# A gated cross-attention block: other unit orders at both ends, an expert mix without the copied gate row, and extra matmuls that fill TensorE's pauses

**Trace summary.** The page is one execution under the profiler, slowest core; times in us unless marked ns, Lnnn a source line. Parts: engine busy times, 40 slices in busy tenths (PEclk is TensorE's granted clock), DMA queues, the critical chain, the costliest instruction groups (busy, mean ns, idle before and its releaser), DMA issues.

```text
span 1283.6 us, 30942 instructions
## 1 busy us (share of the span) xinstructions
PE 1203.1 (94%) x12011; PEld 460.7 (36%) x12011; DVE 1060.8 (83%) x1346; ACT 1050.8 (82%) x1964; POOL 350.8 (27%) x359
## 2 busy tenths in 40 slices
PE   3698999999999999999999999999999999999877
PEld 1223333323334333343334333343334433343234
DVE  5888888879898998989898998889898899989112
ACT  1168879879998999889998899889998899889861
POOL 3461131504242043404233043413324032000100
PEclk7679989989999999999999999999999999999896
DMA  6983526454372545555462655545264655400100
GB/s 168 209 161 86 120 55 143 95 108 113 99 143 71 124 105 122 123 108 121 96 136 66 132 111 108 137 95 120 67 148 86 134 121 105 89 13 26 34 9 9
DMA packets 65587, 132.14 MB, mean 103 GB/s; under 512 B 13721, under 2 KB 40674, under 8 KB 62466
## 3 DMA queue, kind: packets, MB, share of 16 engines
q1 hardware_dynamic: 64510, 129.42, 45.8%
q10 hardware_dynamic: 932, 0.75, 0.2%
HBM read 86.59 MB, written 42.84 MB: 101 GB/s over the span
## 4 chain that ended last, share of the span: by engine, by line
PE 73%; DVE 9%; issue 6%; DMA 5%; ACT 3%; SPq 1%; POOL 1%; ACTq 0%; POOLq 0%; DVEq 0%
PE o_ps L1026 28%; PE a_ps L1008 16%; PE b_ps L990 13%; DVE run_max L1192 6%; PE a_ps L893 5%; PE a_ps L889 3%; DMA vctx<-ctx_t 3%; ACT probs L758 2%; PE a_ps L882 2%; PE b_ps L967 2%; PE b_ps L916 1%; PE a_ps L861 1%; DMA r_dram<-den 1%; ACT L773 1%; PE a_ps L873 1%
## 5 line engine op out<-in xcount | busy, mean ns | idle before, releaser
L758 ACT ACTIVATE probs<-a_ps 128x512 f32<-128x512 f32 (+1 forms) x1664 | 901.9, 595 | 121.2 <-PE a_ps L1008 106.9
L1192 DVE TENSOR_REDUCE run_max<-b_ps 128x2 f32<-128x1024 f32 x767 | 898.1, 1219 | 111.1 <-PE b_ps L990 103.2
L1026 PE MATMUL o_ps<-probs,v_op 128*32 128x256 f32 (+1 forms) x5368 | 507.5, 449 | 1.3 <-ACT probs L758 0.6
L1008 PE MATMUL a_ps<-q_op,k_op 51*128 51x256 bf16 (+1 forms) x3328 | 330.6, 277 | 18.5 <-ACT probs L758 14.6
L990 PE MATMUL b_ps<-k_op,q_op 48*128 48x512 bf16 x2046 | 316.0, 342 | 22.7 <-DVE run_max L1192 16.0
L1008 PEld LDWEIGHTS a_ps<-q_op,k_op 51*128 51x128 bf16 (+1 forms) x3328 | 108.2, 96 | 351.2 <-ACT probs L758 306.4
L1026 PEld LDWEIGHTS o_ps<-probs,v_op 128*32 128x32 f32 x5368 | 107.6, 108 | 188.0 <-issue 114.7
L990 PEld LDWEIGHTS b_ps<-k_op,q_op 48*128 48x128 bf16 x2046 | 87.2, 95 | 141.9 <-DVE run_max L1192 82.4
L653 POOL TENSOR_TENSOR k_parts<-k_t,one 128x400 bf16<-128x400 f32 (+1 forms) x60 | 51.4, 856 | 203.3 <-ACT k_t L779 202.1
L664 POOL TENSOR_TENSOR rstd_q<-rstd_q,minus_half 128x4 f32<-128x4 f32 x8 | 8.7, 1083 | 285.3 <-DVE rstd_q L1092 285.3
L893 PE MATMUL a_ps<-wv_s,vctx 128*128 128x128 f32 (+1 forms) x416 | 66.2, 301 | 5.9 <-DMA vctx<-ctx_t 4.5
(11 more groups left out here) (124 smaller groups left out, 597.8 us busy)
## 6 DMA issues: line engine op xcount, KB each, us to landing
k_op<-k_dram SPq DMA_DIRECT2D x62, 400.2 KB, 6.8
k_dram<-k_parts SPq DMA_DIRECT2D x30, 600.4 KB, 6.4
vctx<-ctx_t SPq DMA_DIRECT2D x16, 800.5 KB, 10.6
k_op<-k_dram SPq DMA_DIRECT2D x62, 200.1 KB, 7.5
kctx<-ctx_t SPq DMA_DIRECT2D x15, 800.5 KB, 4.9
o_dram<-o_s SPq DMA_DIRECT2D x30, 256.0 KB, 2.0
g_all<-g_dram SPq DMA_DIRECT2D x14, 512.0 KB, 6.4
k_dram<-k_parts SPq DMA_DIRECT2D x30, 200.1 KB, 5.8
```

The source lines that it names most:

```text
L758: act.activation(probs[0:keys, unit % PB, :], a_ps[at % AB][0:keys, :], ACT.Exp, scale=SCALE).then_inc(a_taken, 1)
L1008: last = pe.matmul(a_ps[(at + side) % AB][0:KEYS[t], SEQ * a:SEQ * a + SEQ], k_op[buf][rows, slot, 128 * t:128 * t + KEYS[t]], q_op[buf][r ...
L1026: last = pe.matmul(o_ps[32 * j:32 * j + 32, cols], v_op[s // 2 % 2][0:KEYS[t], t, GP * (s % 2) + j, :], probs[0:KEYS[t], unit % PB, cols], ...
L1192: dve.tensor_reduce(run_max[:, t, :, p, c:c + 1].rearrange("q v o -> q (v o)"), slot[:, :, :], AX.X, ALU.max).then_inc(b_taken, 1)
```

**Timings so far.**

| what | before |
|---|---|
| time, median of 3 runs (range) | 1282.12 us (1279.38 to 1286.63) |
| the profiled execution: its time, its span | 1285.7 us, 1283.6 us |
| TensorE matmul (PE) busy | 1203.1 us (94%) |
| VectorE (DVE) busy | 1060.8 us (83%) |
| ScalarE (ACT) busy | 1050.8 us (82%) |
| GpSimd (POOL) busy | 350.8 us (27%) |

**Reference program.**

```python
def _L0_xattn_ref(v, k, q, ...):
    qh = _split_heads(q @ wq_w.T + wq_b)
    kh = _split_heads(k @ wk_w.T + wk_b)
    vh = _split_heads(v @ wv_w.T + wv_b)
    logits = jnp.einsum('bhqd,bhkd->bhqk', qh, kh) * scale
    attn = jax.nn.softmax(logits, axis=-1)
    out = jnp.einsum('bhqk,bhkd->bhqd', attn, vh)
    return out.transpose(0, 2, 1, 3).reshape(B, S, D_MODEL) @ dense_w.T + dense_b

def _L0_ffn_ref(x, ...):
    scores = jax.nn.sigmoid(x @ gate_W) * route_scale
    topk_scores, topk_idx = jax.lax.top_k(scores, K)
    topk_w = topk_scores / topk_scores.sum(-1, keepdims=True)
    gate_full = jnp.einsum('bsk,bske->bse', topk_w, jax.nn.one_hot(topk_idx, E, dtype=x.dtype))
    h = jax.nn.gelu(jnp.einsum('bsd,edh->bseh', x, W1) + b1, approximate=False)
    y = jnp.einsum('bseh,ehd->bsed', h, W2) + b2
    shared = jax.nn.gelu(x @ Ws1 + bs1, approximate=False) @ Ws2 + bs2
    return jnp.einsum('bse,bsed->bsd', gate_full, y) + shared

x = x + tanh(g_xattn) * _L0_xattn_ref(ctx, ctx, _layernorm(x), ...)
x = x + tanh(g_ffn) * _L0_ffn_ref(_layernorm(x), ...)
```

**Patch.** At the start, the four value projections of batch 0 are set behind row units 8, 11, 14 and 17 and not 3, 6, 9 and 12; the key parts of the third key group are stored before the values' context is loaded; and from the twelfth row unit of the first step on, a bfloat16 matmul of 256 columns, whose result nobody reads, goes into `o_ps` behind each row unit. In the steps, the loads of the operands three steps ahead are issued behind the context load and the spreading of the sums. At the end, two of the four output units (FY) of the chunk before the last move from step 31 to behind the last dense layer, the other two to other places in step 31; such unread matmuls are set behind OT, AT, FT and the moved FY units; and the gates of the last chunk are spread over the hidden rows straight from the token-major gates by 32 matmuls against the identity, without the turned and copied gate row `g_t`, which now is needed for the shared product alone, at the end.

```diff
...
 FULL = GP * QTILES * RUNS
 SUNITS = FULL + QTILES
 S_AHEAD = 10
+
+BUSY = {"V": 6, "OT": 5, "AT": 4, "FY": 8, "FT": 5}
 S_TURN = 4
+S_ALONE = 12
...
     events = [("S", n) for n in range(SUNITS)]
     for i in range(4):
-        events.insert(events.index(("S", 3 * i + 3)), ("A", ("V", 0, i)))
+        events.insert(events.index(("S", 3 * i + 8)), ("A", ("V", 0, i)))
         events.insert(events.index(("S", 2 * i + 13)), ("A", ("K", 1, i)))
     return events, [("A", ("T", 0, 0))] + [("S", n) for n in range(SUNITS, SUNITS + S_TURN)]
...
     c, b = CHUNKS - 1, BATCH - 1
     during = ORDER[STEPS - 1]
     during.insert(len(during) // 3, ("B", ("OT", 0, 0)))
-    for i in range(4):
-        at = len(during) * (9 + i) // 14
-        during[at:at] = [("Y", ("FY", c - 1, i)), ("Z", ("FY", c - 1, i))]
+    for i in range(2):
+        for at, half in enumerate("YZ"):
+            during.insert(len(during) * (16 + 6 * i + 3 * at) // 32, (half, ("FY", c - 1, i)))
     ORDER[STEPS] = [e for e in ORDER[STEPS] if e[0] in "VW"] + [("B", ("OT", 1, 0)), ("A", ("AT", b, 0)),
                                                                ("B", ("D", b, 0))]
+    ORDER[STEPS] += [(half, ("FY", c - 1, i)) for i in (2, 3) for half in "YZ"]
     ORDER[STEPS + 1] = [("A", ("FT", c, 0)), ("A", ("FL", c, 0))]
-    ORDER[STEPS + 2] = [("A", ("FH", c, i)) for i in range(GELU_TILES + 1)] + [("A", ("FG", c, 0))]
-    for s in range(STEPS + 3, LAST + 1):
+    ORDER[STEPS + 2] = [("A", ("FH", c, i)) for i in range(GELU_TILES + 1)]
+    ORDER[STEPS + 3] = [("A", ("FG", c, 0))]
+    for s in range(STEPS + 4, LAST + 1):
         ORDER[s] = []
...
         hid_s = sb("hid_s", [HID + EXPERTS + 1, CHUNK])
         g_t, spare = hid_s[HID:HID + EXPERTS, :], sb("spare", [1, 1])
         y_s = sb("y_s", [128, 4, 128])
-        pick_s = sb("pick_s", [HID + EXPERTS, GELU_TILES, 128])
         sum_inv, attn_tok = sb("sum_inv", [128, 4, 4]), sb("attn_tok", [128, QTILES, 2, 2, GP, DH])
         key_in, first_in, const_in, ones_set = (sem(n) for n in ("key_in", "first_in", "const_in", "ones_set"))
...
         folds = [(gx_s, g_attn), (gf_s, g_ffn), (bv_s, bv), (wd_s, wd), (bd_s, bd)]
         consts = [(route_s, route), (earlier, earlier_in),
                   (gate_s, gate_w), (w1_s, w1), (ws1_s, ws1), (w2_s, w2), (ws2_s[0:HID, :], ws2),
-                  (ws2_s[HID:HID + EXPERTS + 1, :], b2s), (pick_s[HID:HID + EXPERTS], pick_in), (b1_s, b1), (bs1_s, bs1)]
+                  (ws2_s[HID:HID + EXPERTS + 1, :], b2s), (b1_s, b1), (bs1_s, bs1)]
         def keys_split(engine, b):
...
             store_group(0)
             store_queries(sp, 0, [1], q0_written)
             load_group(0)
+            store_group(2)
             load(vctx, ctx_t[0]).then_inc(vctx_in, 16)
-            store_group(2)
             store_group(1)
             load_group(2)
             load_context("K", kctx, 1, kctx_in)
...
                     move_maxima(sp, 0, [0])
                 if s % 2 == 1 and 0 < b + 2 < BATCH:
                     store_keys(b + 2)
-                if 2 <= s + 3 < STEPS:
-                    load_operands(s + 3)
                 if s % 2 == 0 and 0 < b + 1 < BATCH:
                     load_context("V", vctx, b + 1, vctx_in)
                 if s % 2 == 0 and 0 <= b - 1 < BATCH - 1:
                     spread_sums(b - 1)
+                if 2 <= s + 3 < STEPS:
+                    load_operands(s + 3)
                 if s % 4 == 2 and 0 <= (s - 6) // 4 < CHUNKS - 1:
                     spread_gates((s - 6) // 4)
                 if 0 < s + 1 < STEPS:
...
                     last = pe.transpose(slot[:, 0, 128 * i:128 * i + 128], o_s[h][:, cols], ident[:, :])
                 last.then_inc(b_filled, 1)
+            def keep_busy(n, bank=b_ps[0][:, 1, :]):
+
+                for _ in range(n):
+                    pe.matmul(bank[:, 256:512], ident_b[:, :],
+                              ident_b[:, :].unsqueeze(1).broadcast_to([128, 2, 128]), start=True, stop=True)
+
             def last_output():
+                c = CHUNKS - 1
+                at = A_AT["FG", c, 0]
+                banks = [o_ps, a_ps[(at + 1) % AB], a_ps[(at + 2) % AB], o_ps]
                 y = [b_ps[i // 2][:, i % 2, 0:128] for i in range(4)]
                 toks = [slice(128 * i, 128 * i + 128) for i in range(4)]
                 def spread(m):
-                    if m >= AB:
-                        pe.wait_ge(pick_taken, m + 1 - AB)
-                    pe.matmul(a_ps[m % AB][:, :], pick_s[HID:HID + EXPERTS, m, :], g_t, start=True,
-                              stop=True).then_inc(pick_filled, 1)
+                    if m in (1, 2):
+                        pe.wait_ge(a_taken, at + m + 1 - AB)
+                    if m == 3:
+                        pe.wait_ge(pick_taken, 1)
+                    for t in range(4):
+                        for e in range(2):
+                            gates = g_tok[:, t, 2 * m + e:2 * m + e + 1].broadcast_to([128, HID])
+                            last = pe.matmul(banks[m][HID * e:HID * e + HID, toks[t]], gates, ident[:, :],
+                                             start=True, stop=True)
+                    last.then_inc(pick_filled, 1)
                 def grow(m):
                     pe.wait_ge(pick_taken, m + 1)
                     for i in range(4):
-                        last = pe.matmul(y[i], hid[:, m, toks[i]], w2_s[:, m, :], start=False,
+                        last = pe.matmul(y[i], hid[:, m, toks[i]], w2_s[:, m, :], start=(m == 0),
                                          stop=(m == GELU_TILES - 1), skip_group_check=True)
                         if m == GELU_TILES - 1:
                             last.then_inc(y_filled, 1)
-                pe.wait_ge(a_taken, a_done("FG", CHUNKS - 1))
+                pe.wait_ge(gate_seq, GATE_OPS * CHUNKS)
+                pe.wait_ge(o_copied, STEPS)
                 spread(0)
+                spread(1)
                 pe.wait_ge(b_taken, max(B_DONE.values()))
+                grow(0)
+                spread(2)
+                grow(1)
+                a_unit("FG", c, 0)
+                spread(3)
+                grow(2)
+                pe.wait_ge(a_taken, a_done("FG", c))
                 for i in range(4):
-                    pe.matmul(y[i], hid_s[:, toks[i]], ws2_s[:, :], start=True, stop=False, skip_group_check=True)
-                spread(1)
-                for m in range(GELU_TILES):
-                    grow(m)
-                    if m + 2 < GELU_TILES:
-                        spread(m + 2)
+                    pe.matmul(y[i], hid_s[:, toks[i]], ws2_s[:, :], start=False, stop=False, skip_group_check=True)
+                grow(3)
             def ffn_output(c, i, half):
                 tok = slice(128 * i, 128 * i + 128)
...
                     pe.wait_ge(first_in, 16 * len(firsts))
                 a_unit(*unit)
             fold_bias()
+            pe.wait_ge(ident_cast, 1)
             pe.wait_ge(wv_in, 16)
             for s in range(FIRST, LAST + 1):
                 if s == 0:
...
                         values(unit, [0, 1])
                     elif kind == "S":
                         row_scores(unit)
+                        if s < 0 and unit >= S_ALONE:
+                            keep_busy(1, o_ps)
+                    elif unit == ("FG", CHUNKS - 1, 0):
+                        last_output()
                     elif kind == "A":
                         a_unit(*unit)
+                        if s >= STEPS and unit[0] in BUSY:
+                            keep_busy(BUSY[unit[0]])
                     elif unit[0] == "OT":
+                        if unit[1] == 1:
+                            pe.wait_ge(b_taken, b_done("D", BATCH - 2))
+                            keep_busy(BUSY["V"])
                         turn_outputs(unit[1])
+                        if unit[1] == 1:
+                            keep_busy(BUSY["OT"])
                     elif kind == "B":
                         dense(unit[1])
                     else:
                         ffn_output(unit[1], unit[2], "YZ".index(kind))
-            last_output()
+                        if unit == ("FY", CHUNKS - 2, 3) and kind == "Z":
+                            keep_busy(BUSY["FY"])
         @block.vector
...
             def last_output():
+                at = A_AT["FG", CHUNKS - 1, 0]
+                banks = [o_ps, a_ps[(at + 1) % AB], a_ps[(at + 2) % AB], o_ps]
                 for m in range(GELU_TILES):
+                    dve.wait_ge(a_taken, a_done("FH", CHUNKS - 1, m))
                     dve.wait_ge(pick_filled, m + 1)
-                    dve.tensor_tensor(hid[:, m, :], hid[:, m, :], a_ps[m % AB][:, :], ALU.mult).then_inc(pick_taken, 1)
+                    dve.tensor_tensor(hid[:, m, :], hid[:, m, :], banks[m][:, :], ALU.mult).then_inc(pick_taken, 1)
                 dve.wait_ge(out_done, 16 * (CHUNKS - 1))
                 for i in range(4):
```

**Effect.** Faster: a run takes 1.4% less time than it did.

The changed kernel takes 1264.32 us (median of 4 runs, 1262.32 to 1264.63) where the kernel before takes 1282.07 us on the same chip (4 runs, 1279.38 to 1286.63): a ratio of 0.9855, with a 95% interval of 0.9825 to 0.9885. The profiled execution has a span of 1262.6 us, against 1283.6 us.

A forecast was written before the change was run, and what follows sets the result against it. Three full engines bound the middle, half-clock TensorE the two ends; tail about 8 us, moved output units one or two, start 3: 13 us less, so 1269 us, 8 times in 10 between 1260 and 1278 us.

The forecast's parts named there:

- the four terms: Whole kernel: tail about 8 us, moved output units one or two more, start 3 us, middle barely touched.
- The two moved output units and the unread matmuls fill the pause: Tail: they fill TensorE's 4.18 us pause ahead of the turn of the normalised tokens and the hidden matmuls.
- if these fillers don't hold the clock, it ends near 1290 us: Tail, strongest opposing case: 28 fillers and 32 spreads at half clock outweigh the early gates; slower overall had 0.06.
- The gates are spread some 3 us earlier: Tail: spreading begins when the gates are ready, no longer behind slow hidden matmuls, turned gates and a copy; some 3 us.
- a turn that gives back 1.5 us: Tail: if the clock stays up, the turn of the normalised tokens and its neighbours give back about 1.5 us.
- the rest is 4 us shorter at full clock: Tail, from the spreading of the gates to the end: 15.0 us become some 11 us, 4 us less.
- The tail gives 8 us: Tail: all its gains together, with TensorE at full clock, come to about 8 us.
- the two output units out of the last step one or two more: Last step: taking two output units out of it gains one or two us more.
- In the middle the change barely touches the three full engines: Middle of the run: three engines are full at once, so the change barely touches them.
- The start gives 3 us: Start: full rows first and a clock kept up give at most 2 and 4 us, counted as 3 us together.

**Why the prediction was right, and where its steps were not.**

The time forecast, 1269 us in a range of 1260 to 1278 us, held the 1264.32 us measured; 13 us less were forecast, and 17.75 us came. The side, the main place (the tail) and the main mechanism (TensorE at full clock there) were right. What holds the clock, and two of the four terms, were not: the tail and the middle gave more than forecast and the start less, so that the misses partly cancel. That the time came so near is in part luck.

**The main cause** of the 17.75 us is that TensorE keeps its full clock through the tail, from the turn of the last outputs to the end: 37.3 us became 26.4 us, at a granted clock of 0.98 in place of 0.62. With the end alone changed (start and load order as before) the kernel took 0.9901 of the time before. Two things hold the clock there, and each is worth some 5 to 7 us. The first is work in the pause of 4.18 us behind the last dense layer: with that pause empty again (the two output units back in step 31, no unread matmuls) the tail took 31.5 us. The second is the shape of the matmuls that spread the gates: with the old spreads, which feed 8 rows of the array, the tail took 33.2 us, and the clock fell to 1.2 GHz in the middle of an unbroken row of matmuls; with these spreads padded to 72 rows it took 26.8 us.

- *The two moved output units and the unread matmuls fill the pause; if these fillers don't hold the clock, it ends near 1290 us.* The pause was right, but the unread matmuls hardly count. With all 28 unread matmuls of the end taken out the tail took 27.25 us, 0.8 us more, and the kernel 1266.84 us. The two output units that were moved into the pause fill it by themselves: at half clock they last as long as the pause, and the clock is back at the turn that ends it. With the units and the unread matmuls both out of the pause the kernel took 1269.25 us; no run came near 1290 us. Whether the unread matmuls alone would hold the clock was not run.
- *The gates are spread some 3 us earlier, behind a turn that gives back 1.5 us, and the rest is 4 us shorter at full clock.* The sum was a little low: from the turn of the last outputs to the first spread 19.8 us became 14.1, and the spreads and output matmuls behind it 15.0 us became 9.6. The reasons were half missed. Late gates spread with matmuls of 72 rows, 64 of them with zero weights, gave a tail of 26.8 us, so early gates and small spreads together are worth 0.4 us: the first spread comes 1.6 us earlier, but from there the 32 small spreads and the rest take 9.6 us, where four padded ones and the rest took 8.4. What the new spreads bring is that they feed 128 rows and not 8. That the pause for the copied row was not to blame was seen too: with it filled the tail was still 33.6 us.
- *The tail gives 8 us, the two output units out of the last step one or two more.* The tail gave 10.9, and the units 2.1 us: with all four in step 31 it took 52.4 us, with two 50.3, at the same time at half clock (3.4 us), and likewise 56.0 and 53.9 at 13.6 us.
- *In the middle the change barely touches the three full engines.* This step failed. The load of the values' context, put ahead of the operand loads that nothing needs for three steps, ended TensorE's waits for it behind the start: 4.5 to 8.9 us of waits in the three kernels with the old order, none in the seven with the new. With that order alone put back, the waits were back, 8.9 us of them. The stretch from the maxima of step 1 to those of step 31 took 1089.2 to 1091.6 us in the traces with the old order and 1084.2 to 1086.0 us with the new. The time of a whole execution scatters too much to show these 3.5 to 5 us. The page before hints at it: the context load holds 3% of the chain that ended last. The waits go with a low clock: in that stretch it was at half for 17.0 to 20.5 us with the old order and for 3.4 to 6.8 us with the new. Behind each of the five longest waits, 2.08 to 2.88 us, TensorE went on at half clock; behind the shorter ones it did not, and one low stretch of 10.2 us in the kernel before follows none of them. The Trainium skill, "TensorE: Matmul & The Clock Gate", section "HAM oscillation — how this bites in real kernels", tells of a loop that begins each tile at half clock behind a wait for a transfer; its waits are longer than these five, which had the same effect.
- *The start gives 3 us.* At most about one came, and it isn't clear of the scatter: the maxima of step 1 stood at 100.2 and before at 101.1 us, but in other traces with the same start at 96.9 to 102.3 us. The 18 unread matmuls behind the row units have no part in it that can be measured (without them 100.6 us and, as a whole, 1262.95 us). The rows began 4.2 us earlier, since the context load no longer ran ahead of the queries, and TensorE then waited 5.70 us for that context (0.62 us in another trace with the same start): a load moved away from one wait became the next one.

The spans of the two profiles differ by 21.0 us: 10.9 in the tail, 3.5 in the middle, 0.9 at the start and 5.7 in step 31. Of these 5.7 us the moved units are 2.1. The other 3.6 us go with the clock, which was low in step 31 for 13.6 us in the one and for 3.4 us in the other, and that is not the change: the changed kernel without the unread matmuls of the end, whose program is the same up to that point, had 13.6 us there too, and other runs none. Without them 17.4 us are left, near the 17.75 us measured. The Trainium skill, "TensorE: Matmul & The Clock Gate", section "What's actually happening", says that one kernel has a different number of slow matmuls from run to run, at its start; the traces show such a spread in step 31, near the end, with 0 to 13.6 us. Why that stretch is long in one execution and absent in another stays open.

**What to carry to other kernels.**

Where TensorE is at half clock although its records stand back to back, look at the shape of the matmuls and not for idle time alone: here spreads that fed 8 rows lost the clock, and the same product padded to 72 rows with zero weights kept it, which alone would have brought nearly all that the new spreads brought. Fill a pause with real work that was going to run anyway, before adding matmuls whose result nobody reads. In a queue that issues loads in order, put the load that is needed next ahead of those needed steps later. What such waits cost is not their sum: with the old order of the loads the middle held 7.0 us of waits and 10.2 us more at half clock than in the changed kernel, and was 3.5 us longer.

**What was not expected of the hardware.**

- Matmuls of 8 rows by 512 columns, alternating with ones of 73 and 128 rows and with no gap in the records, took the granted clock from 1.0 to 0.5 within about 3 us (1.12 us for the first spread, 2.07 us for the third); with 72 rows the clock stayed at 1.0 for the whole 26.8 us of the tail.
- One and the same row of instructions in step 31 ran with 0, 3.4 or 13.6 us at half clock in different executions, which alone moves that step from 49.0 to 53.9 us.
